# The next batch's first tile is transposed and projected inside the last stage, the batch loop is unrolled without a barrier, and row maxima travel in two transfers

**Trace summary.** The page is one execution under the profiler, slowest core; times in us unless marked ns, Lnnn a source line. Parts: engine busy times, 40 slices in busy tenths (PEclk is TensorE's granted clock), DMA queues, the critical chain, the costliest instruction groups (busy, mean ns, idle before and its releaser), DMA issues.

```text
span 2222.6 us, 42066 instructions
## 1 busy us (share of the span) xinstructions
PE 1948.9 (88%) x12963; PEld 986.7 (44%) x12963; DVE 1315.7 (59%) x2863; ACT 1088.9 (49%) x1664; POOL 698.8 (31%) x985
## 2 busy tenths in 40 slices
PE   5999999979999999799999997989999969999930
PEld 3534435545344355453443554433435545555520
DVE  4679846636788466357984654579846512222248
ACT  2557773335577733355777333557763322222236
POOL 2212224632122246321222462212224622332245
PEclk9879999988799999887999998889999989999975
DMA  2122233310000022100000111000002359999978
GB/s 74 69 96 97 97 115 117 138 64 5 12 12 12 30 88 84 47 1 12 12 12 30 64 58 44 1 12 12 12 21 67 142 180 363 361 362 362 362 237 306
DMA packets 101223, 232.87 MB, mean 105 GB/s; under 512 B 23655, under 2 KB 23655, under 8 KB 92816
## 3 DMA queue, kind: packets, MB, share of 16 engines
q1 hardware_dynamic: 74160, 191.07, 23.2%
q0 software_dynamic: 24576, 35.07, 6.6%
q10 hardware_dynamic: 2272, 4.06, 0.5%
HBM read 141.59 MB, written 126.48 MB: 121 GB/s over the span
## 4 chain that ended last, share of the span: by engine, by line
PE 61%; DVE 11%; DMA 10%; issue 7%; ACT 3%; DVEq 2%; POOL 2%; another core or an unknown queue 2%; SPq 1%; POOLq 1%; ACTq 0%
PE ps L794 11%; DVE rmax L1309 8%; PE ps L733 8%; DMA ew_sb<-w_ew_dram 7%; PE ps L688 6%; PE ps L970 4%; PE ps L814 4%; PE ps L915 3%; PE ps L943 3%; PE ps L956 3%; PE ps L689 3%; PE ps L708 2%; PE ps L944 2%; PE ps L740 2%
## 5 line engine op out<-in xcount | busy, mean ns | idle before, releaser
L1309 DVE TENSOR_REDUCE rmax<-ps 128x1 f32<-128x512 f32 (+3 forms) x1280 | 732.4, 632 | 192.1 <-PE ps L743 115.0
L1121 ACT ACTIVATE pr<-ps 128x1024 f32<-128x1024 f32 (+3 forms) x768 | 587.0, 813 | 247.7 <-PE ps L814 240.6
L733 PE MATMUL ps<-kT,qT 48*128 48x512 f16 (+3 forms) x1536 | 399.2, 351 | 34.1 <-DVE rmax L1309 24.2
L794 PE MATMUL ps<-pr,v_ones 128*32 128x512 f32 (+3 forms) x3072 | 350.1, 531 | 3.1 <-ACT raw L1112 1.6
L1584 POOL TENSOR_SCALAR_AFFINE_SELECT pr<-pr 128x512 f32<-128x512 f32 x256 | 161.6, 636 | 512.3 <-ACT pr L1121 511.3
L814 PE MATMUL ps<-qT,kT 50*128 50x512 f16 (+3 forms) x1536 | 305.8, 348 | 12.4 <-DMA qT<-mT 7.3
L733 PEld LDWEIGHTS ps<-kT,qT 48*128 48x128 f16 x1536 | 123.0, 95 | 348.0 <-DVE rmax L1309 285.8
L1629 POOL DMA_INDIRECT dispatch_scratch<-x,slot_i x192 | 190.3, 991 | 72.4 <-issue 57.1
L970 PE MATMUL ps<-ew_sb,gxT 128*128 128x384 f32 x512 | 190.9, 496 | 8.2 <-DMA ew_sb<-w_ew_dram 8.2
L740 PE MATMUL ps<-above,sel 64*128 64x128 bf16 x1024 | 189.8, 226 | 0.0
L1648 POOL DMA_INDIRECT acc_scratch<-eo,etok x64 | 98.6, 1540 | 246.3 <-DVE eo L1451 219.7
(11 more groups left out here) (158 smaller groups left out, 2652.4 us busy)
## 6 DMA issues: line engine op xcount, KB each, us to landing
ew_sb<-w_ew_dram SPq DMA_DIRECT2D x64, 1152.0 KB, 10.2
dispatch_scratch<-blank SPq DMA_DIRECT2D x8, 2308.0 KB, 8.6
gx<-dispatch_scratch SPq DMA_DIRECT2D x64, 288.5 KB, 10.2
xin<-x_dram SPq DMA_DIRECT2D x32, 256.0 KB
acc_scratch<-blank SPq DMA_DIRECT2D x32, 256.0 KB, 2.1
xres<-x_dram SPq DMA_DIRECT2D x32, 256.0 KB
x_scratch<-x SPq DMA_DIRECT2D x32, 256.0 KB, 2.0
acc_scratch<-ysh SPq DMA_DIRECT2D x32, 256.0 KB
```

Of the source, the lines that this page charges most:

```text
L733: last = pe.matmul(o, qT[r:r + SROWS, half, 2 * g + h // 2, q % QPH * P:(q % QPH + 1) * P], kT[r:r + SROWS, g, kh * HALF:kh * HALF + w], s ...
L794: last = pe.matmul(ps[32 * h:32 * h + 32, 6, c0:HALF], v_ones[g % 2][:, kt, :], pr[i % SLOTS][:, h, 0:HALF - c0], start=kt == 0, stop=kt = ...
L1121: act.activation(pr[i % SLOTS][:, 2 * pair:2 * pair + 2, 0:HALF - c0], ps[:, 2 + 2 * pair:4 + 2 * pair, 0:HALF - c0], ACT.Exp, scale=facto ...
L1309: dve.tensor_reduce(dst[:, heads[0] % 2, heads[0] // 2:heads[0] // 2 + n, q % QPH], ps[:, BANK_OF[item], 0:n * w].rearrange("p (h k) -> p ...
```

**Starting point.**

| | us |
|---|---|
| time, median of 3 runs | 2201.94 (2200.23 to 2209.27) |
| profiled execution, its own time | 2224.34 |
| span of the profile | 2222.6 |
| TensorE matmul busy | 1948.9 (88%) |
| VectorE busy | 1315.7 (59%) |
| ScalarE busy | 1088.9 (49%) |
| GpSimd busy | 698.8 (31%) |
| 436 to 475, around the first batch boundary: TensorE busy, of 39.0; mean granted clock | 25.69; 0.78 |
| 475 to 533, QKV stage of the second batch: TensorE busy, of 58.0; mean granted clock | 54.78; 1.00 |
| 533 to 800, its attention and the start of its last stage: TensorE busy, of 267.0; mean granted clock | 247.97; 0.91 |

**Task.**

```python
x = x + layernorm(attention(layernorm(x)))            # rope, causal, softmax, @ Wo
h = layernorm(x)
scores = softmax(h @ gate_w.T); topk_w, topk_idx = top_k(scores, 6)
# per expert: at most 128 tokens, in token order
routed = scatter_add(down(silu(g) * u) * weight)      # gathered rows of h
shared = (silu(h @ shared_gate_w.T) * (h @ shared_up_w.T)) @ shared_down_w.T
x = x + layernorm(routed + shared)
```

**Patch.**

- The loop over the batches is unrolled on every engine: `b` is a number where it was a register, and the conditional blocks become plain ones. The barrier between batches is gone; one remains after the last batch.
- TensorE transposes the next batch's tile 0 into PSUM bank 0 and multiplies it by the QKV weights in step TT+1 (the last but one) of the last stage, ahead of that step's routing and shared expert. ScalarE copies the transposed tile in the same step.
- VectorE takes the statistics of the next batch's tiles 0 and 1 in step TT-2 and normalises them in step TT-1; GpSimd's powers for them follow the sends of step TT-2.
- Tile 1's transpose waits for the last tile's slots, and its QKV matmuls for the last `ysh`.
- GpSimd waits for all sent rows in step 1 of the next QKV stage, and not at the end of its own batch. In step 1, VectorE rotates tile 0 before it normalises tile 2.
- Row maxima are laid out by parity and part, so that two transfers of two rows each do what four of one row did. The planner's constant for their time goes from 2.1 to 3.6, which changes the order of the attention instructions.
- A spacer tile `below` keeps the tiles of the QKV stage clear of those of the last stage.

```diff
@@ -118,7 +118,7 @@
 
 def plan_attention():
 
-    LAT, DRAIN, ROWS = 0.06, 0.17, 2.1
+    LAT, DRAIN, ROWS = 0.06, 0.17, 3.6
     FAR = 1e9
     pe, act, pool = [], [], []
     now = {"pe": 0.0, "act": 0.5, "dve": 3.0, "pool": 2.0}
@@ -387,6 +387,7 @@
         qa = ExitStack()
         qT = sb("qT", [P, 2, H // 2, HALF], f16, qa)
         wa = ExitStack()
+        sb("below", [P, 4 * D], f32, wa)
         xT = [sb(f"xT{k}", [P, DC, P], f32, wa) for k in range(2)]
         rot_a = sb("rot_a", [P, NROT, HD], f32, wa)
         rot_b = sb("rot_b", [P, NROT, HD], f32, wa)
@@ -504,21 +505,16 @@
 
         block = ctx.enter_context(nc.Block())
 
-        ENGINES, PHASES = 5, 1
+        ENGINES = 5
 
         def wait_apart(eng, s, value):
 
             eng.wait_ge(s, value)
             eng.sem_inc(waits_passed, 1)
 
-        def end_phase(eng, b):
-
-            eng.drain().then_inc(phase_end, 1)
-            wait_apart(eng, phase_end, (b + 1) * ENGINES)
-
         def end_late_phase(eng, k):
             eng.drain().then_inc(phase_end, 1)
-            eng.wait_ge(phase_end, (NB * PHASES + k + 1) * ENGINES)
+            eng.wait_ge(phase_end, (k + 1) * ENGINES)
 
         x_t = x.rearrange("(n p) d -> n p d", p=P)
         out_t = out.rearrange("(n p) d -> n p d", p=P)
@@ -541,7 +537,7 @@
             def load_x(b, t):
                 sp.dma_start(xin[t % 2][:], x_t[bass.ds(TT * b + t, 1)].squeeze(0)).then_inc(x_in[t % 2], 16)
 
-            with sp.Fori(0, NB) as b:
+            for b in range(NB):
 
                 for t in range(2, TT):
                     sp.wait_ge(xn_ready, TT * b + t - 1)
@@ -551,11 +547,10 @@
                 def rows(g, half):
                     gg = KVH * b + g
                     sp.wait_ge(maxT_copied, 2 * gg + half + 1)
-                    for part in range(2):
-                        for parity in range(2):
-                            row = ROWT * parity + SROWS + part
-                            sp.dma_start(qT[row:row + 1, half, bass.ds(2 * g, 2), :],
-                                         mT[half][16 * part + 8 * parity:16 * part + 8 * parity + 8, :]).then_inc(max_rows[half], 16)
+                    for parity in range(2):
+                        row = ROWT * parity + SROWS
+                        sp.dma_start(qT[row:row + 2, half, bass.ds(2 * g, 2), :],
+                                     mT[half][16 * parity:16 * parity + 16, :]).then_inc(max_rows[half], 16)
                 rows(0, 0)
 
 
@@ -564,7 +559,7 @@
 
                 def clear(g):
                     sp.dma_start(acc2_t[bass.ds(TT * b + g, 1)].squeeze(0), blank[:, 0:D]).then_inc(acc_blank, 16)
-                    with sp.If(b < 1):
+                    if b < 1:
                         sp.dma_start(blank_rows[bass.ds(g, 1)].squeeze(0),
                                      blank[:].unsqueeze(1).broadcast_to((P, E // KVH, ROW))).then_inc(disp_blank, 16)
 
@@ -582,8 +577,8 @@
                 wait_apart(sp, xn_ready, TT * (b + 1))
 
 
-                with sp.If(b < NB - 1):
-                    following = nc.s_assert_within(b + 1, 0, NB - 1, skip_runtime_bounds_check_because="b < NB - 1 here")
+                if b < NB - 1:
+                    following = b + 1
                     for t in range(2):
                         load_x(following, t)
                 for s in range(TT + 3):
@@ -599,10 +594,9 @@
                         sp.wait_ge(ysh_ready, TT * b + t + 1)
                         sp.dma_start(acc_t[bass.ds(TT * b + t, 1)].squeeze(0), ysh[t % 2][:]).then_inc(ysh_out[t % 2], 16)
                     if s == TT - 2:
-                        with sp.If(b > NB - 2):
+                        if b > NB - 2:
                             for k in range(WSLOTS):
                                 load_weights(k, k)
-                end_phase(sp, b)
             for k in range(2):
                 sp.wait_ge(x1_out[k], 16 * (TT // 2 * NB + 1))
                 sp.wait_ge(ysh_out[k], 16 * (TT // 2 * NB + 1))
@@ -667,24 +661,29 @@
             def bank2(k):
                 return ps[:, 2 * k:2 * k + 2, :].rearrange("p a n -> p (a n)")
 
-            with pe.Fori(0, NB) as b:
-
-                def x_transpose(t):
+            for b in range(NB):
+
+                def x_transpose(b, t):
                     n = TT * b + t
                     pe.wait_ge(xn_ready, n + 1)
                     if t >= 1:
                         pe.wait_ge(xt_copied, n)
+                    if t == 1 and b >= 1:
+                        pe.wait_ge(slot_ready, TT * b)
+                    bank = XTB if t else 0
                     for c in range(DC):
-                        last = pe.transpose(ps[:, XTB, c * P:(c + 1) * P], xn[t % 2][:, c * P:(c + 1) * P], id_f[:])
+                        last = pe.transpose(ps[:, bank, c * P:(c + 1) * P], xn[t % 2][:, c * P:(c + 1) * P], id_f[:])
                     last.then_inc(xt_done, 1)
 
-                def qkv_chunk(t, c):
+                def qkv_chunk(b, t, c):
                     n = TT * b + t
                     acc = bank2(t % 2)
                     if c == 0:
                         pe.wait_ge(xt_copied, n + 1)
                         if t >= 2:
                             pe.wait_ge(qkv_read, n - 1)
+                        if t == 1 and b >= 1:
+                            pe.wait_ge(ysh_ready, TT * b)
                     pe.matmul(acc[:, 0:512], xT[t % 2][:, c, :], wqkv_sb[:, c, 0:512], start=c == 0, stop=c == DC - 1)
                     last = pe.matmul(acc[:, 512:NQKV], xT[t % 2][:, c, :], wqkv_sb[:, c, 512:NQKV],
                                      start=c == 0, stop=c == DC - 1)
@@ -761,18 +760,19 @@
                     else:
                         max_transpose(items[0], BANK_OF[items[0]])
 
-                x_transpose(0)
+                if b == 0:
+                    x_transpose(0, 0)
                 for s in range(TT + 1):
                     early = [item for step, item in EARLY if step == s]
                     for c in range(DC):
-                        if s < TT:
-                            qkv_chunk(s, c)
+                        if s < TT and (s or b == 0):
+                            qkv_chunk(b, s, c)
                         if s >= 2 and c < 3:
                             stack_transpose(s - 2, c)
                         if early and (c >= 1 or s == TT):
                             ring([early.pop(0)])
                     if s + 1 < TT:
-                        x_transpose(s + 1)
+                        x_transpose(b, s + 1)
                     for item in early:
                         ring([item])
 
@@ -800,9 +800,9 @@
                     gg = KVH * b + g
                     qh, kt, c0 = PUNITS[i]
                     if i == 0 and pair == 0:
-                        pe.wait_ge(max_rows[0], 64 * (gg + 1))
+                        pe.wait_ge(max_rows[0], 32 * (gg + 1))
                     if i == HALF1 and pair == 0:
-                        pe.wait_ge(max_rows[1], 64 * (gg + 1))
+                        pe.wait_ge(max_rows[1], 32 * (gg + 1))
                     if i >= 1 or g >= 1:
                         pe.wait_ge(exp_done, 2 * NP * gg + 2 * i + pair - 1)
                     elif pair == 0:
@@ -892,8 +892,13 @@
                         else:
                             pe.wait_ge(anT_copied, n)
                         out_transpose(t, 2)
+                    if s == TT + 1 and b < NB - 1:
+                        x_transpose(b + 1, 0)
                     if 1 <= s - 2 < TT:
                         x2_transpose(s - 2)
+                    if s == TT + 1 and b < NB - 1:
+                        for c in range(DC):
+                            qkv_chunk(b + 1, 0, c)
                     t = s
                     if t < TT:
                         attention_out(t, 0)
@@ -955,7 +960,6 @@
                         for c in range(SIC):
                             last = pe.matmul(ps[:, 3, :], hidT[:, c, :], shdn_sb[:, c, :], start=c == 0, stop=c == SIC - 1)
                         last.then_inc(dn_done, 1)
-                end_phase(pe, b)
             end_late_phase(pe, 0)
 
 
@@ -1038,11 +1042,12 @@
             act.wait_ge(scale_ready, 1)
             factor = act.alloc_register("factor")
             act.reg_load(factor, unscale[0:1, 0:1].bitcast(i32))
-            with act.Fori(0, NB) as b:
-
-                def copy_xT(t):
+            for b in range(NB):
+
+                def copy_xT(b, t):
                     act.wait_ge(xt_done, TT * b + t + 1)
-                    act.activation(xT[t % 2][:].rearrange("p c j -> p (c j)"), ps[:, 6, :], ACT.Copy).then_inc(xt_copied, 1)
+                    act.activation(xT[t % 2][:].rearrange("p c j -> p (c j)"), ps[:, 6 if t else 0, :],
+                                   ACT.Copy).then_inc(xt_copied, 1)
 
                 def copy_stack(t, j):
                     n = TT * b + t
@@ -1070,7 +1075,8 @@
 
```

(64 more changed lines are left out.)

**Predicted.** Around a batch boundary a chain of waits, not throughput, was taken to bound the kernel. Three boundaries at 15 us (45) plus 5 us for row maxima give 50: 2202 - 50 = 2152 us, range 2115 to 2182.

**After the run.** Faster: a run takes 1.6% less time than it did.

The changed kernel takes 2169.73 us (median of 4 runs, 2167.25 to 2172.71) against 2201.09 us before (2197.97 to 2209.27) on the same chip: ratio 0.9835, 95% interval 0.9807 to 0.9863, a gain of 31 us by the medians, 36 by the ratio and 30 to 42 by its interval. Its profiled execution took 2169.93 us, at the median.

A forecast was written before the change was run, and what follows sets the result against it.

The forecast's parts named there:

- 15 us for each of three batch boundaries: At batch boundaries: tile 1 starts 18 us earlier, less 3 us for VectorE's statistics and GpSimd; 45 us in all.
- tile 0 leaves the path, so the next batch goes on as much earlier as tile 1's product does: At each batch boundary: without barrier, jump and tile 0 on the path, tile 1 starts at about 456, not 474.45 us.
- that power as a cost of its own: At each boundary: GpSimd's power for tile 2 behind six sends, together with VectorE's moved statistics, costs 3 us.
- The step on where tile 0's work hides: Last stage: tile 0's product, about 5.3 us of TensorE plus 0.6 for its transpose, falls mostly beneath ScalarE's 8.78 us wait.
- The last product at full clock: Last stage: the last shared-expert product takes near 2.7 us instead of 5.33, because TensorE has been busier.
- The term for the row maxima: Attention: two issues take half of four's 3.05 us; of TensorE's 7.3 us waiting for rows, 5 us are gained.
- Constants in place of register sums count as nothing: Unrolled batch loop: constants in place of register sums were counted as no gain.
- The strongest way to the other side: Attention: later transposed scores starve ScalarE's exponentials and unrolled code waits for instructions; 15 us lost per batch, about 2215 us.

**Why the prediction held in direction and range, and why its sum was too large.**

The forecast was 2152 us with a range of 2115 to 2182, from a gain of 50 us: 15 us for each of three batch boundaries and 5 us for the row maxima. The kernel takes 2169.73 us against 2201.09, a gain of 31 us by the medians, 36 by the ratio (30 to 42 by its interval). Direction and range hold; the sum was too large by 19 us (14 by the ratio), and its two terms missed in opposite directions.

**The main cause of the gain** is three things, the jump back the largest with 16 us, and none of them is tile 0's overlap:

- The jump back. With the batch loop alone unrolled and the barrier kept, the kernel took 2189.79 us against 2205.57 on the same chip, 16 us less. The time from the last shared-expert tile's copy to the next batch's first QKV product fell from 6.6 to 6.8 us to 2.0 at each boundary, 14 us for three. (With the loop went its conditional blocks; the two were not told apart.)
- The row maxima. With four transfers and the old order put back alone, the changed kernel took 2180.96 us, 11 us more. With the old order alone and two transfers it took 2169.63, no more than with the new order, so the transfers do it and the order does nothing that can be measured.
- What is left of the change without tile 0, that is the missing barrier and the early statistics: some 8 us. It was not run by itself. The unrolled kernel with the barrier took 2189.79 us, the changed kernel with tile 0 put back 2170.96; of that difference of 19 us the transfers are 11. The profiles of these two show where it lies: the three boundaries are 14.7 us shorter, 4.3 of it between the last copy and tile 0's product, and the other 10.3 because the last shared-expert product and tile 0's ran at TensorE's full clock, where the kernel with the barrier was mostly at half (the last product 2.84 us against 4.54 to 5.48). Which of the edits keeps the clock up is not shown.

The three come to 35 us against before on that chip, which took 2205.57, close to the 36 of the ratio.

**The step that failed: "tile 0 leaves the path, so the next batch goes on as much earlier as tile 1's product does."** Tile 1's product did start earlier, by 16 to 17 us at each boundary counted from the start of the last stage (154.4 to 138.0 us, 153.5 to 137.6, 154.4 to 137.5), close to the 18 forecast. But tile 1 was the wrong place to stop the count. With tile 0's transpose and product put back into their own batch, the kernel took 2170.96 us, 1 us from the changed kernel. What the move took from the boundary, 4.0 to 4.5 us, it gave back in the QKV stage behind it, which took 72.1 to 73.9 us instead of 69.5. Tile 2 could not follow: its power on GpSimd stood behind the six sends of the last tile, which go on until 458.2, while TensorE was through with tile 1 at 458.5 and then idled 2.4 us for a tile that was transposed only at 461; and behind that idling its granted clock was at half from 462.1 to 465.5, which made the head of tile 2's product slower still. Bringing tile 2's load, statistics and power ahead of those sends gave 2160.08 us, 9.7 us less, with the QKV stage back at 69.5. Bringing the load alone forward gave 2169.29 us, nothing, since the power still stood behind the sends. The prediction named that power as a cost of its own, within 3 us for each boundary; the QKV stages show 2.6 to 4.4, and that is nearly all that tile 0's move had brought.

**The step on where tile 0's work hides held for the most part.** It was expected to fall beneath ScalarE's wait of 8.78 us before the last Silu. With tile 0 in the last stage that wait disappears from the chain; without, it is there (8.61 us), and the last stage ends 2.1 to 2.5 us earlier. So 6 us of work on TensorE cost about 2. The Silu itself does not come sooner: counted from the start of the last stage it starts at 129.6 to 130.2 us in before and at 129.9 to 130.4 with tile 0's work in, where TensorE's matmuls now end only 0.04 us ahead of it. What the wait is stays open: in the trace of before the matmuls that it waits for have been done for 3.9 to 5.6 us, and it is in the last batch of before and of after alike (8.8 and 8.6 us).

**The last product at full clock held in size, but not for the reason given.** It takes 2.86 us for a forecast of 2.7, where it took 5.33 with TensorE's granted clock at half from 450.4 on, 3.8 us into an idle time of 4.1. The forecast said "because TensorE has been busier", with tile 0's work. But with tile 0 put back into its own batch the product takes 2.84 us at all three boundaries too, at full clock. At the first boundary TensorE idles 2.2 us ahead of it, and the unrolled kernel with its barrier, with the same 2.2 us there, takes 4.54. So that number was right in part by luck.

**The term for the row maxima was too small: 5 us for 11.** It was sized by the 7.3 us that TensorE was seen to wait for the rows. With four transfers back that wait is 7.6 us, and with two it is gone, but the attention stages are 9.5 us longer, 873.6 us against 864.1, and the boundaries 6.7 in sum, with stretches at half clock. That rows which come 1.6 us later move other waits as well is likely, but was not shown: TensorE's waits for GpSimd's maxima are 16.1 us with four transfers and 13.7 in the changed kernel, but 16.0 with two transfers in the old order, which is as fast. The Trainium skill, in "DMA: Bandwidth & Descriptors", section "Rules for kernel authors", advises to coalesce many small transfers into one; this case agrees, with 3.07 us of issue for four, 1.48 for two, and 11 us of the kernel's time. The same page of the Trainium skill, in "Issuing engines are not separate DMA queues", calls the time that a sequencer takes to initiate a transfer "usually small relative to the DMA itself". Here it was not: the measurement decides. In the chain of waits of before one issue takes 0.66 us against 1.71 from the last issue to the landing, and four in a row, 3.05, take more than that landing:

```profile
121.01 0.66 SPq L557
...
121.80 1.71 DMA qT<-mT
```

**"Constants in place of register sums count as nothing" is not refuted.** Unrolling was worth 16 us, but 14 of them are at the jump; its attention stages, 871.5 us, are 2 to 6 shorter than in the two profiles of before, which themselves differ by 3.5.

**The rows came from an execution longer than the median.** They were read from one of 2224 us, and the sum was taken from a median of 2202. In a second profile, of 2210 us, the three boundaries are 0.7 to 1.9 us shorter and attention 3.5 us. Profiling as such does not lengthen a kernel: the other profiled executions lie within 4.3 us of their medians, on either side. Against the second profile the stages of after give 45.6 us less at the boundaries, 10.5 more in the QKV stages and 9.7 less in attention, 45 in all; against the first 49.3, 10.5 and 13.2, which is 52. The experts' part varied by 6 us between executions of the same code, which the change does not explain.

**The strongest way to the other side did not come:** the planner's later transposed scores changed nothing (2169.63 us with the old order), and the share of issue in the chain of waits fell from 7% in before to 5% in the changed kernel, with the code unrolled.

**What to carry to other kernels.**

When work is moved across a seam of a pipeline, follow the next two or three tiles, not the first one: the head start is worth only what the slowest chain of the following tiles lets through, and here six indirect sends ahead of one tiny instruction in GpSimd's order took nearly all of it. A transfer's cost in a dependent chain can be more than the wait that the profile names for it: 11 us here, where the profile named 7.3. Where an engine falls idle at a seam, look at the clock of the work behind it too: of what the boundaries lost besides the jump, more was half clock (10.3 us) than waiting (4.3 us). And set the profiled execution beside the median before lengths are read from it: 23 us of difference are as large as the effects that are to be forecast.

**What was not expected of the hardware.**

- A jump back over a long loop body cost each boundary about 4.7 us (6.6 to 6.8 us from the last copy to the first product with the loop, 2.0 with the loop unrolled, both with the barrier); 3.4 to 3.5 us of it stand in the chain as issue alone.
- In before, ScalarE's last Silu of a batch starts 8.6 to 8.8 us after its table load, although the trace has the matmuls that it waits for ended 3.9 to 5.6 us earlier. In the first batch TensorE's semaphore updates for three groups of matmuls, which end at 444.03, 446.61 and 446.67, all come between 449.60 and 449.72. Six microseconds of other matmuls ahead of them fill the wait, and the Silu starts no earlier. It was not found out why.
- The granted clock fell to half at 450.4 in before, where TensorE had been idle for 3.8 us, and at 462.1 in after, where it had idled 2.4 us, transposed for 0.65 and idled again. With tile 0 put back, an idle time of 2.2 us left it at full.
